# A flow convolution in three float32r products instead of one float32 product

**Profile.** One profiled execution on the slowest core, in us unless ns is written; L12 is line 12 of the kernel. 1 busy time (PEld: TensorE's weight loads), 2 busy tenths in 40 slices (PEclk: granted clock), 3 DMA queues, 4 the chain that ended last, 5 costly groups with the idle time before them and its releaser, 6 DMA issues.

```text
span 3193.7 us, 46844 instructions
## 1 busy us (share of the span) xinstructions
PE 2992.8 (94%) x13658; PEld 2061.4 (65%) x13658; DVE 2266.4 (71%) x3933; ACT 2327.0 (73%) x3951; POOL 2217.4 (69%) x3264
## 2 busy tenths in 40 slices
PE   1677999999999999999999999999999999999998
PEld 1334666666666666666666666666666666666676
DVE  5134777777777777777777777777777777777776
ACT  1356777778778777777777787777778777877664
POOL 3646777777777778677777777777776566656664
PEclk9799999999999999999999999999999999999999
DMA  5313555555555555555555555555554544554565
GB/s 152 104 52 90 132 135 131 124 131 137 136 120 135 137 130 127 134 131 137 132 130 124 132 137 140 123 133 131 131 116 101 121 102 110 116 117 106 115 140 108
DMA packets 282444, 394.35 MB, mean 123 GB/s; under 512 B 32416, under 2 KB 257296, under 8 KB 257520
## 3 DMA queue, kind: packets, MB, share of 16 engines
q1 hardware_dynamic: 280800, 388.82, 52.3%
q10 hardware_dynamic: 1392, 2.55, 0.3%
HBM read 278.84 MB, written 69.21 MB: 109 GB/s over the span
## 4 chain that ended last, share of the span: by engine, by line
PE 67%; ACT 11%; POOL 9%; issue 5%; DVE 3%; DMA 2%; SPq 2%; ACTq 0%; POOLq 0%; DVEq 0%
PE PP L1118 25%; PE CP L1054 10%; PE PP L1120 8%; PE TP L1100 5%; PE HP L1068 4%; PE PX L1112 3%; PE PP L1122 3%; PE PP L1121 3%; POOL XL L651 2%; ACT XS L767 2%; ACT XL L763 2%; PE HP L1064 1%; ACT SZ L774 1%; PE OP L1084 1%; ACT XH L764 1%
## 5 line engine op out<-in xcount | busy, mean ns | idle before, releaser
L1118 PE MATMUL PP<-XL,WA 128*128 128x512 f32 x4608 | 1167.1, 398 | 0.0
L1118 PEld LDWEIGHTS PP<-XL,WA 128*128 128x128 f32 x4608 | 874.7, 190 | 197.4 <-issue 1.0
L651 POOL TENSOR_TENSOR XL<-XO,XH 64x774 fp32r<-64x774 f32 x384 | 710.7, 1851 | 30.8
L623 POOL TENSOR_TENSOR E<-E,MX 128x256 f32<-128x256 f32 x256 | 162.3, 634 | 713.6 <-DVE MX L909 712.9
L1054 PE MATMUL CP<-WT,K 128*128 128x512 f32 x1024 | 555.3, 624 | 29.0 <-ACT LC L796 22.7
L896 DVE SCALAR_TENSOR_TENSOR T<-PP,cbias,CB 128x512 f32<-128x512 f32 x512 | 380.7, 744 | 273.7 <-PE PP L1122 273.0
L955 DVE TENSOR_TENSOR XO<-PX,SZ 64x512 f32<-64x512 f32 x512 | 350.2, 684 | 264.2 <-ACT SZ L774 258.3
L774 ACT ACTIVATE SZ<-PX 64x512 f32<-64x512 f32 x512 | 304.7, 595 | 296.6 <-DVE PX L899 289.6
L1120 PE MATMUL PP<-XH,WB 128*128 128x512 f32 x1536 | 444.5, 397 | 0.0
L899 DVE SCALAR_TENSOR_TENSOR PX<-PX,VEC,T 128x512 f32<-128x512 f32 x512 | 388.6, 759 | 18.1
L780 ACT ACTIVATE WT<-TP 128x512 f32<-128x512 f32 x512 | 306.3, 598 | 69.8 <-PE TP L1100 58.2
(11 more groups left out here) (150 smaller groups left out, 4476.0 us busy)
## 6 DMA issues: line engine op xcount, KB each, us to landing
CB<-ce_maps SPq DMA_DIRECT2D x256, 512.0 KB, 6.6
XO<-in_x SPq DMA_DIRECT2D x120, 576.0 KB, 5.8
out<-XO SPq DMA_DIRECT2D x128, 512.0 KB, 4.4
XC<-in_x SPq DMA_DIRECT2D x112, 512.0 KB, 3.9
HW<-E SPq DMA_DIRECT2D x512, 56.0 KB, 1.9
HW<-E SPq DMA_DIRECT2D x512, 7.5 KB, 2.0
HL<-LE SPq DMA_DIRECT2D x128, 56.0 KB, 1.9
LC<-in_x SPq DMA_DIRECT2D x5, 1024.0 KB, 15.5
```

Of the source, the lines that this page charges most:

```text
L651: nc.gpsimd.tensor_tensor(XL[0:C, lines], XF[:, lines], XH[0:C, lines].bitcast(f32), ALU.subtract).then_inc(lo_made, 1)
L1118: nc.tensor.matmul(acc[:], WA[:, tap], XL[:, o + dr:o + dr + 2, dc:dc + W], start=(tap == 0), stop=False)
```

**Timings so far.**

| | before |
|---|---|
| time, median of 3 runs | 3204.57 us (3202.37 to 3205.58) |
| profiled execution, its own time | 3195.51 us |
| profiled execution, span | 3193.7 us |
| granted TensorE clock, mean | 0.988 |
| TensorE (PE) busy | 2992.8 us, 94% |
| VectorE (DVE) busy | 2266.4 us, 71% |
| ScalarE (ACT) busy | 2327.0 us, 73% |
| GpSimd (POOL) busy | 2217.4 us, 69% |
| chain that ended last | PE 67%, ACT 11%, POOL 9%, issue 5%, DVE 3% |

**Task.**

```python
cur = flow_pref_logits
for _ in range(3):
    w = softmax(cur, axis=1)                                   # 8 channels
    u = concatenate([w, flow_pref_logits], axis=1)             # 16 channels
    d = lrelu(bn_eval(conv(u, fuc_w1, fuc_b1, pad=1), bn2_g, bn2_b))   # the flow convolution, 32 channels
    cur = cur + conv(d, fuc_w2, fuc_b2)
final_fw = softmax(cur, axis=1)
convergence = sigmoid(calculate_inflow(final_fw))
entropy = -sum(final_fw * log(final_fw + 1e-8)) / log(8)
gully, ridge = split(conv(x, carver_w, carver_b, pad=1), 2, axis=1)
out = x + conv(concatenate([x, convergence * gully, entropy * ridge], axis=1), fusion_w, fusion_b)
```

**Patch.** The weights K1 of the flow convolution are split once into a float32r part K1 and a remainder K1L. ScalarE now writes WT as float32r, and VectorE makes the remainder WL = TP - WT for each of the 512 tiles, in the slot before the convolution, after its own reading of CP and ahead of its addition into the output. The convolution becomes K1 x WT + K1L x WT + K1 x WL in one accumulation; the third product waits for WL, and the transposes that refill TP wait for it too. The weights are loaded into a staging place in CB, and the DMA scratch is set to 8192 bytes.

```diff
-        K1 = sb("K1", [P, 2, P])
+        K1 = sb("K1", [P, 2, P], f32r)
+        K1L = sb("K1L", [P, 2, P], f32r)
...
-        WT = sb("WT", [P, 2, BANK])
+        WT = sb("WT", [P, 2, BANK], f32r)
+        WL = sb("WL", [P, 2, BANK], f32r)
...
+            c.step(nc.gpsimd.tensor_copy(K1[:], K1F))
+            c.step(nc.gpsimd.tensor_tensor(K1L[:], K1F, K1[:].bitcast(f32), ALU.subtract))
...
+                if s + 1 in S.conv:
+                    n = S.conv_no[S.conv[s + 1]]
+                    dve.wait_ge(wt_made, n)
+                    if n > 2:
+                        dve.wait_ge(conv_made, n - 2)
+                    nc.vector.tensor_tensor(WL[:, n % 2], TP[:], WT[:, n % 2].bitcast(f32), ALU.subtract).then_inc(wl_made, 1)
...
+                part = 1 if tile[0] == "lc" else 0
                 pe.wait_ge(wt_made, n)
                 if n > 1:
                     pe.wait_ge(cp_read, n - 1)
-                nc.tensor.matmul(CP[:], K1[:, 1 if tile[0] == "lc" else 0, :], WT[:, n % 2], start=True,
-                                 stop=True).then_inc(conv_made, 1)
+                nc.tensor.matmul(CP[:], K1[:, part], WT[:, n % 2], start=True, stop=False)
+                nc.tensor.matmul(CP[:], K1L[:, part], WT[:, n % 2], start=False, stop=False)
+                pe.wait_ge(wl_made, n)
+                nc.tensor.matmul(CP[:], K1[:, part], WL[:, n % 2], start=False, stop=True).then_inc(conv_made, 1)
...
                 if n > 1:
                     pe.wait_ge(wt_made, n - 1)
+                    pe.wait_ge(wl_made, n - 1)
...
-    nc = bacc.Bacc("TRN2", target_bir_lowering=False, num_devices=1)
+    nc = bacc.Bacc("TRN2", target_bir_lowering=False, num_devices=1, dynamic_dma_scratch_size=8192)
```

More of the change, by code:

```diff
@@ L269, in program @@
         MT = CBf[0:QPX * PARTS, 2048:2048 + 4 * P].rearrange("p (k m) -> p k m", k=4)
+        K1F = CBf[:, 2560:2560 + 2 * P].rearrange("p (v m) -> p v m", v=2)
         LCf = LC[:].rearrange("p g n -> p (g n)")
@@ L299, in program @@
         wt_made = sem("wt_made")
+        wl_made = sem("wl_made")
         conv_made = sem("conv_made")
@@ L678, in _ @@
             for dst, src in [(VEC[:], vec), (ID[:], ident), (MK, mask), (CW, carver), (WF, wfgr), (WFX, wfx),
-                             (W2P[:], w2p), (K1[:], fuc1), (K2[:], fuc2)]:
+                             (W2P[:], w2p), (K1F, fuc1), (K2[:], fuc2)]:
                 act.dma_start(dst, src).then_inc(weights_loaded, 16)
```

**Effect.** The edit cost 11.2% of the run time.

The kernel became slower: 3562.36 us (median of 4 runs, 3557.52 to 3565.19) against 3203.47 us before (4 runs), a ratio of 1.1118 with a 95% interval of 1.1105 to 1.1131. That is 359 us more, far above the forecast of 3153 us and its range of 3090 to 3230 us. The profiled execution has a span of 3555.7 us at a granted TensorE clock of 0.986 (0.988 before).

What follows compares the result with a forecast made beforehand. The prediction took TensorE to bound the kernel where the change acts. From 3204.6 us it took off 97 us for TensorE's saving and added 45 us given back to VectorE, about 3153 us, range 3090 to 3230 us.

Steps and rivals of the forecast that it cites:

- TensorE bounds the kernel: Where the change acts, TensorE was taken as the limit: busy 94% of the span, 67% of the chain that ended last.
- Three products save 0.15 to 0.23 us per tile: On TensorE, per flow convolution: three float32r products replace one float32 product, saving about 0.19 us, 97 us over 512 tiles.
- The subtraction costs 348 us of VectorE's time: On VectorE: 512 subtractions at 0.68 us each, raising it from 71% to over 80% busy, fitting on average.
- the stretch with the maps: Four of every eight slots: VectorE would need 24.9 us against TensorE's 24.2 us, giving back 0.7 us in each of 64 blocks.
- In the lighter slots: Slots outside the heavy four: VectorE waits there for TensorE or ScalarE, and the subtraction was to fall into these gaps.
- The way to the slower side: VectorE's lag carries over, losing 2.7 us in each of 64 blocks: 173 us against 97, 3280 us; slower had chance 0.21.

**Why the prediction was wrong.**

The main cause of the 359 us is an order, not a load. VectorE works through its program in order, and the new subtraction WL waits for WT, ScalarE's copy of the transposed input, made in the same slot. Behind the subtraction stand VectorE's output addition XO and the softmax's input. In half of the slots ScalarE's next exponential, and with it its whole next slot, waits for that input; in the others ScalarE waits for VectorE's next sum of a main tile (PX). Copy and subtraction thus became links of a loop between the two engines. In the slot ahead of the maps one turn, from one output addition to the next, has a median of 5.05 us before and 6.39 us after; it is 5.67 us where the kernel before gets the wait alone, 5.93 us where the subtraction behind the wait is cut to 64 of 512 columns, and 5.05 us where the whole subtraction stands behind the softmax's input. With the wait taken away and a subtraction of the same size left in its place the kernel took 3180.74 us, 382 us less than the changed kernel and 22 us less than before.

- **TensorE bounds the kernel, by 94% busy and 67% of the chain.** True before; after, it is 84% busy and 8% of the chain. That it binds held only as long as no loop of the other engines was longer than its slot.
- **Three products save 0.15 to 0.23 us per tile, 97 us in all.** Per tile the step held, at its lower end: 0.16 us in the trace, where 0.19 us was used. In the sum it was mis-sized: with the products alone the kernel gained 33 us, in part because TensorE then waited longer for GpSimd's rows and for ScalarE's reading of the product's bank CP (37 us more). The Trainium skill, in "FP8 and Floating Point Precision", section "TensorE Precision Notes", says that a true float32 product makes four passes through the array; the trace comes near to that: four times the 0.232 us of a float32r product is 0.93 us, and the float32 product took 0.85 to 0.96 us, 3.7 to 4.1 times as long.
- **The subtraction costs 348 us of VectorE's time and makes it the slower engine only in the stretch with the maps, 45 us.** The size was right (353.9 us), the effect was not: the load without the wait cost 10 us against the products alone. That 354 us of new work stands beside 359 us of new time is therefore no sign of a cause.
- **"In the lighter slots VectorE waits for TensorE or ScalarE and the subtraction falls into these gaps."** This is the step that failed. The gap before the output addition was a wait for ScalarE's SZ (258.3 us in 323 waits), the copy of the tile's upper half, and in ScalarE's program the copy WT comes after SZ. The subtraction could not run in that gap; it made a longer one, 709.5 us of idle time in 379 waits. Both facts stood before the run, one in the idle times of the profile and one in the code of ScalarE. The step took work for what was work and a wait: without its wait the subtraction did fall into the gaps, as against the products alone VectorE's idle time before the output addition went from 289.2 to 160.1 us, and before its next operation on TensorE's main tile from 242.8 to 123.8 us. A wait alone, added to the kernel before without any work, cost 110 us.
- **The way to the slower side was put at 3280 us, by a lag of VectorE in the heavy stretches.** The direction came, by another mechanism and about 280 us further. It isn't confined to the stretch with the maps. By VectorE's starts of the operation T, its first on each main tile, between 800 and 2400 us, sorted by the slot's place in a block of eight, a block took 52.6 us against 46.6 us; the four slots that grew most (by 1.3 to 2.0 us each) are the three in which ScalarE must first read a group of second-layer products and the one in which the maps begin; of the other four one grew by 0.75 us and three became shorter.

Taken as steps from one kernel to the next, the products alone gained 33 us, VectorE's load on top of them lost 10 us, and the wait with the subtraction behind it lost 382 us. Of those 382 us the length of the subtraction makes up more than half: on 64 instead of 512 columns the kernel took 3357.25 us, 205 us less. With wait and full length moved behind the softmax's input it took 3284.87 us, still more than before; there TensorE's third product waited 86.6 us for the low part. Whether the low part can be made on another engine, or a slot earlier, wasn't tried.

The Trainium skill, in "Perfetto Trace Analysis", section "Identifying the Most-Contended Engine", takes the engine with the highest occupancy as the one to optimize first, with TensorE judged by other measures than its matmuls' busy share. That would be VectorE here, 72% busy after the change (TensorE's weight loads took 60%), and the measurement decides otherwise: with the wait gone VectorE was 80% busy and the kernel faster. What bound the changed kernel was the length of a loop between VectorE (72%) and ScalarE (66%), which hold 61% of the chain, and no busy share shows it.

**What to carry to other kernels.**

When an instruction is put into an engine with free time, ask which wait it brings into that engine's order and what stands behind it: if the engine that it waits for itself waits for something further down the same order, the instruction and all that it waits for become a loop, and its length is paid in every slot in which nothing else takes longer. A gap in an engine is only room for work whose inputs are ready before the gap ends. To tell load from order on a chip, run the work without its wait and the wait without its work.

**What the runs showed of the hardware.**

The subtraction of 512 columns from PSUM took 0.69 us, as the output addition did (0.68 us), and 0.225 us on 64 columns. Three float32r products took 0.69 and 0.80 us from the first start to the start of what followed, where one float32 product of the same shape took 0.86 and 0.96 us. What was not expected is a matter of the program: a wait that brought no work cost 3.4%.
